# Copying V's transpose on ScalarE, and moving route weights, stores and the tail's first loads earlier

**Trace summary.** How to read it: one execution, slowest core, us unless ns; L and a number is a source line. 1 busy time by engine, 2 the same in 40 slices (tenths; PEclk the granted TensorE clock), 3 DMA queues, 4 the chain that set the end, 5 groups by cost and what they waited for, 6 DMA issues and landing times.

```text
span 590.8 us, 14254 instructions
## 1 busy us (share of the span) xinstructions
PE 557.8 (94%) x4286; PEld 335.0 (57%) x4286; DVE 436.4 (74%) x801; ACT 451.9 (76%) x594; POOL 270.7 (46%) x483
## 2 busy tenths in 40 slices
PE   9778998789999999999999999999999999999994
PEld 4434455455556555565666555565655665555662
DVE  7996996857767676867777676867678676758386
ACT  6579998648787887878787877878786878778541
POOL 1223594325454554445454545444554545445440
PEclk9889999989999999999999999999999999999996
DMA  3972138616566574656566665656565666746442
GB/s 111 338 241 109 31 117 254 180 20 192 173 200 179 174 184 155 145 154 184 152 192 178 196 184 158 153 176 152 147 199 155 200 178 188 191 138 167 82 97 53
DMA packets 124054, 95.66 MB, mean 162 GB/s; under 512 B 78272, under 2 KB 88768, under 8 KB 123456
## 3 DMA queue, kind: packets, MB, share of 16 engines
q1 hardware_dynamic: 122976, 95.26, 56.6%
q10 hardware_dynamic: 1056, 0.13, 0.1%
HBM read 31.26 MB, written 13.76 MB: 76 GB/s over the span
## 4 chain that ended last, share of the span: by engine, by line
PE 62%; DVE 11%; issue 7%; ACT 7%; DMA 6%; SPq 5%; ACTq 0%; DVEq 0%
PE ps_av L1342 19%; PE ps_s L1314 12%; PE ps_x L1362 9%; PE ps_x L1294 7%; PE ps_x L1296 5%; PE ps_x L1295 5%; DMA sums<-raw_sums 3%; ACT wts L579 2%; DMA running_sums<-cum 2%; SPq L310 2%; PE ps_x L1373 2%; ACT sil L598 1%; PE ps_x L1384 1%; DVE qk_parts L895 1%; SPq L433 1%
## 5 line engine op out<-in xcount | busy, mean ns | idle before, releaser
L579 ACT ACTIVATE wts<-ps_s 128x1024 f32<-128x1024 f32 x320 | 311.2, 1033 | 53.4 <-PE ps_s L1314 53.4
L484 POOL TENSOR_SCALAR_AFFINE_SELECT wts<-wts 128x256 f32<-128x256 f32 x256 | 154.3, 625 | 151.5 <-ACT wts L579 151.5
L1342 PE MATMUL ps_av<-wts,v_padded 128*10 128x512 f32 (+3 forms) x2048 | 151.1, 436 | 0.8 <-ACT raw_sums L586 0.8
L1314 PE MATMUL ps_s<-q_stack,k_stack 64*128 64x512 f32 (+3 forms) x1024 | 124.3, 349 | 4.4 <-ACT wts L579 3.5
L1314 PEld LDWEIGHTS ps_s<-q_stack,k_stack 64*128 64x128 f32 x1024 | 79.4, 186 | 71.7 <-ACT wts L579 35.1
L480 POOL TENSOR_SCALAR_AFFINE_SELECT wts<-wts 128x256 f32<-128x256 f32 x128 | 53.2, 416 | 115.8 <-ACT wts L579 115.3
L1342 PEld LDWEIGHTS ps_av<-wts,v_padded 128*10 128x10 f32 x2048 | 50.6, 92 | 78.6 <-issue 68.8
L903 DVE TENSOR_TENSOR sil<-sil,chosen 128x512 f32<-128x512 f32 x56 | 46.6, 832 | 43.3 <-ACT sil L598 43.3
L916 DVE TENSOR_TENSOR sil<-ps_x,sil 128x512 f32<-128x512 f32 x70 | 48.4, 692 | 35.5 <-ACT sil L598 20.1
L586 ACT ACTIVATE raw_sums<-ps_av 128x512 f32<-128x512 f32 x64 | 38.3, 599 | 38.4 <-PE ps_av L1342 35.5
L1294 PE MATMUL ps_x<-xa_hi,w_hi 128*128 128x512 f32 x142 | 61.9, 436 | 2.5 <-DVE sil L916 2.5
(11 more groups left out here) (200 smaller groups left out, 715.9 us busy)
## 6 DMA issues: line engine op xcount, KB each, us to landing
q_stack<-qk_parts SPq DMA_DIRECT2D x96, 256.0 KB, 2.8
k_stack<-qk_parts SPq DMA_DIRECT2D x96, 256.0 KB, 3.0
chosen<-choices SPq DMA_DIRECT2D x30, 256.0 KB, 4.0
sums<-raw_sums SPq DMA_DIRECT2D x64, 72.0 KB
running_sums<-cum SPq DMA_DIRECT2D x16, 256.0 KB, 2.3
num<-sums SPq DMA_DIRECT2D x15, 256.0 KB, 3.7
att<-running_sums SPq DMA_DIRECT2D x15, 256.0 KB, 3.2
rec<-recip SPq DMA_DIRECT2D x15, 256.0 KB, 3.6
```

The lines of the kernel that those rows point to most:

```text
L484: nc.gpsimd.affine_select(out=v, in_=v, pattern=[[0, 2], [1, P]], **keep).then_inc(masked, 1)
L579: nc.scalar.activation(wts[:, g % 2, j, :], ps_s[:, u % 2, :], ACT.Square, bias=1.0, scale=0.25).then_inc(squares_ready, 1)
L1314: last = nc.tensor.matmul(ps_s[:, u % 2, a * S + lo:a * S + lo + S - key * P], k_st[rows, 2 * g + k, key * P:(key + 1) * P], q_st[rows, 2 ...
L1342: last = nc.tensor.matmul(ps_av[32 * j:32 * j + VCOLS, key * P:S], vp[:, key, j * NG + g, :], w, start=(n == 0), stop=(n == 3))
```

**Starting point.**

| what | value |
|---|---|
| median of 3 runs | 595.02 us |
| the profiled execution | 592.52 us, span 590.8 us |
| TensorE matmul busy (PE) | 557.8 us, 94% |
| VectorE busy (DVE) | 436.4 us, 74% |
| ScalarE busy (ACT) | 451.9 us, 76% |
| GpSimd busy (POOL) | 270.7 us, 46% |
| mean granted TensorE clock | 0.984 |

**Computes.**

```python
xn = _layernorm(x)
# attention: q, k = feature_map(xn @ Wq), feature_map(xn @ Wk); v = xn @ Wv
qk = jnp.tril(jnp.einsum('bhsd,bhtd->bhst', q, k))
qkv = jnp.einsum('bhst,bhtv->bhsv', qk, v)
denom = jnp.einsum('bhsd,bhsd->bhs', q, jnp.cumsum(k, axis=2))
att = (qkv / (denom[..., None] + EPS)) @ Wo
# experts: top 2 of 8 by sigmoid scores, one mean weight per expert over all tokens
wmean = (topw * m).sum() / jnp.maximum(cnt, 1)
out = out + jnp.where(sel[:, None], _mlp(xf, ...) * wmean, 0)
return x + att + out + shared_mlp(xn)
```

**Modification.** Six moves. (1) In steps with a projection, the copy of V's transpose (`xv`) is made by ScalarE between the two squares of section 7 instead of by VectorE after `attended`. (2) `route_weights(1)` stands at the end of `choices_of_all` instead of after two hidden tiles of step 2. (3) `running_sums_out(1)` is issued before the stacks of batch 2 and the choices. (4) Batch 14's sums are loaded, its reciprocal taken and its round trip done at the end of step 15, ahead of the tail. (5) The round trip of batch 15 is issued right after its sums are asked for, ahead of the residual loads. (6) In `last_experts` VectorE does batch 14's numerator and attended first, and ScalarE copies `hidden_hi(b, 0)` ahead of `attended_hi(a)`.

```diff
--- before.py
+++ after.py
@@ -335,7 +335,7 @@
                     stacks(i, 1)
                     if not one:
                         running_sums_out(i)
-                if experts:
+                if experts and not is_last(f):
                     sums_in(f)
                 sp.wait_ge(raw_ready, p * NG + NG)
                 sp.sem_inc(turns, 1)
@@ -346,9 +346,11 @@
                     sp.dma_start(xres[:, 0:D], w_down[:, TILES - 1]).then_inc(wd_in, 16)
                     sp.dma_start(xres[:, D:2 * D], w_o).then_inc(late_in, 16)
                 if experts:
-                    if isinstance(i, int) and i == NB:
+                    if is_last(f):
                         sums_in(NB - 1)
-                    reciprocal_round(f)
+                        reciprocal_round(NB - 1)
+                    else:
+                        reciprocal_round(f)
                     residual(f)
                 if experts and not is_last(f):
                     sp.wait_ge(hid_masked, f * (TILES - 1) + TILES - 1)
@@ -356,6 +358,10 @@
                     load_chosen(f + 1)
                     if isinstance(i, int) and i == NB - 1:
                         load_chosen(NB - 1)
+                        sums_in(LAST[0])
+                        reciprocal_round(LAST[0])
+                if one:
+                    running_sums_out(1)
                 if project:
                     stacks(n, 0)
                 if one:
@@ -363,10 +369,8 @@
                     load_chosen(0)
                     sp.wait_ge(xt_ready, NB)
                     sp.dma_start(wd_raw, w_down[:, 0:TILES - 1]).then_inc(wd_in, 16)
-                    running_sums_out(1)
                 if isinstance(i, int) and i == NB:
                     residual(NB - 1)
-                    reciprocal_round(NB - 1)
                 if experts:
                     result_out(f, PIECES)
                 if isinstance(i, int) and i == NB:
@@ -611,6 +615,13 @@
                     act.wait_ge(consts, 3)
                 nc.scalar.activation(vp[:].rearrange("p c h w -> p (c h) w")[:, :, 0:DV],
                                      v_bank(b).rearrange("p (k d) -> p k d", d=DV), ACT.Copy).then_inc(vp_ready, 1)
+
+            def values_turned(b):
+
+                act.wait_ge(vt_ps, b + 1)
+                act.wait_ge(v_ps, b)
+                act.wait_ge(cum_ready, b)
+                nc.scalar.activation(xv[:], vt_bank(b), ACT.Copy).then_inc(xv_ready, 1)
 
             def beside_first(k):
 
@@ -723,8 +734,9 @@
                     squares()
                     sums_out_of_psum(i, 0)
                 elif k == 5:
-                    squares()
+                    square(i, 2 * k)
                     silu(f, 4)
+                    square(i, 2 * k + 1)
                     if project:
                         qk_hi(n, 0)
                         qk_hi(n, 1)
@@ -732,7 +744,10 @@
                     squares()
                     sums_out_of_psum(i, 1)
                 elif k == 7:
-                    squares()
+                    square(i, 2 * k)
+                    if project:
+                        values_turned(n)
+                    square(i, 2 * k + 1)
                     if project:
                         qk_hi(n, 2)
                         qk_hi(n, 3)
@@ -758,8 +773,8 @@
                 silu(b, 0)
                 hidden_hi(a, 4)
                 silu(b, 1)
+                hidden_hi(b, 0)
                 attended_hi(a)
-                hidden_hi(b, 0)
                 silu(b, 2)
                 hidden_hi(b, 1)
                 silu(b, 3)
@@ -1119,6 +1134,7 @@
                 dve.wait_ge(qk_ps, 3 * 4)
                 split_x(3, xb_hi, xb_lo, xb_hi_ready, xb_ready)
                 scan(2)
+                route_weights(1)
 
             def iteration(i, attend, project):
                 f, n = i - LAG, i + 1
@@ -1134,8 +1150,6 @@
 
                 hidden(0)
                 hidden(1)
-                if first:
-                    route_weights(1)
                 reciprocal(f)
                 hidden(2)
                 hidden(3)
@@ -1150,19 +1164,18 @@
                 split_x(f + 1, xa_hi, xa_lo, xa_hi_ready, xa_ready)
                 numerator(f)
                 attended(f)
-                if project:
-                    dve.wait_ge(cum_ready, n)
-                    values_turned(n)
                 att_parts(f)
                 if project:
                     qk_lo(n, 2)
                     qk_lo(n, 3)
                     scan(n)
+                else:
+                    reciprocal(LAST[0])
                 result(f)
 
             def reciprocal(f):
                 landed(f, den_in, last_den_in)
-                if not isinstance(f, int) or f > 0:
+                if not (isinstance(f, int) and f in (0, NB - 1)):
                     dve.wait_ge(recip_out, f * 16)
                 at, to = (last_den, last_denr) if very_last(f) else (den[:], denr[:])
                 nc.vector.scalar_tensor_tensor(at, at, 2 * ATT_EPS, count[:], ALU.add,
@@ -1207,7 +1220,8 @@
             def last_experts():
 
                 a, b = LAST
-                reciprocal(a)
+                numerator(a)
+                attended(a)
                 product(a, 0)
                 product(a, 1)
                 parts(a, 0)
@@ -1219,18 +1233,16 @@
                 parts(a, 3)
                 reciprocal(b)
                 parts(a, 4)
-                numerator(a)
-                attended(a)
                 product(b, 0)
                 product(b, 1)
+                parts(b, 0)
                 att_parts(a)
-                parts(b, 0)
                 numerator(b)
                 parts(b, 1)
                 product(b, 2)
                 attended(b)
+                parts(b, 2)
                 product(b, 3)
-                parts(b, 2)
                 product(b, 4)
                 parts(b, 3)
                 att_parts(b)
```

**Predicted.** TensorE was taken to bound the loop, its matmuls busy for 313.57 of 315 us. Loop 0, head 6.5 and tail 4.0 us made 10.5 us, giving 584.5; predicted 585 us, between 581 and 590, faster by over 1% with 0.82.

**After the run.** New time over old: 0.972, so faster.

The changed kernel takes 578.04 us (median of 4 runs, 577.37 to 579.04) against 594.25 us of the kernel before beside it. The ratio is 0.972, with a 95% interval of 0.9672 to 0.9768, so 13.8 to 19.5 us were won. The span of the profiled execution falls by 14.8 us, from 590.8 to 576.0. The profiled execution of the kernel before, 592.52 us, lies 1.7 us under its median and that of the changed kernel, 577.79 us, 0.3 us under its own, so the traces show 1.4 us less than the medians.

A forecast was written before the change was run, and what follows sets the result against it.

The forecast's parts named there:

- 6.5 for the head: Up to step 2: TensorE's waits for hidden tiles and `xv` mostly go, 3.5 us plus 3.0 us, 6.5 us less.
- 3.5 by the route weights: Step 2: route weights moved into VectorE's idle time before it take back most of TensorE's 3.7 us wait for hidden tiles.
- 3.0 by V's copy: Step 2: down products wait only for the weighed `w_down`, ready at 117.81 us, not for `xv`; they started at 120.9.
- 4.0 for the tail: Tail: batch 14's round trip done beforehand, batch 15's earlier; 4.0 us counted, not the sum, as TensorE and VectorE share what follows.
- I count 0 for the loop: Loop: moving a 0.7 us copy to ScalarE delays one square of twenty by about a microsecond while TensorE has other work.
- The delayed square: Loop: with later `qk_hi` copies it holds TensorE up 1.2 us in each of 13 steps, giving 600 us; slower: chance 0.03.
- batch 15's round trip start 3.9 us earlier: Tail: VectorE's 2.3 us for batch 14 leave the crowded stretch, batch 15's silus and masks move up 2 us.

**Why the prediction was wrong.**

The forecast was 585 us from a sum of 10.5 us: 0 for the loop, 6.5 for the head (3.5 by the route weights, 3.0 by V's copy), 4.0 for the tail. The measured time is 578.04 us, 16.2 us under the kernel before and below the range of 581 to 590. The head is here the time up to VectorE's transpose of batch 0's output, in step 2; the loop is the 12 steps behind it; the tail runs from the transpose of batch 13's output, in step 15, to that of batch 15's.

**The step that failed is "I count 0 for the loop".** The loop's 12 steps gave 5.52 us, from 32.69 to 32.27 us each (the first from 33.03 to 32.15). The cause is a line of the diff that the forecast did not price: in section 5 ScalarE makes `silu(f, 4)` between its two squares. TensorE's `projection(1)` writes the PSUM bank that this silu reads and had been standing (waiting idle) 0.30 us for it in each step, and another 0.10 us passed before its second matmul. With the silu put back behind both squares, and nothing else changed, the step was 32.69 us again, the 12 steps 5.49 us longer, and the kernel took 583.71 us; with this move alone on the kernel before, the step was 32.27 us and the kernel won 4.2 us by the medians. 10.5 + 5.5, less 0.6 for step 15, which has no projection and got longer, is 15.4 us, where the traces differ by 14.8 and the medians by 16.2.

**How it was overlooked.** The forecast took it that matmuls are busy for 313.57 of 315 us of the loop as proof that the loop had nothing to give. The Trainium skill, Perfetto Trace Analysis, in the note at its head, says that matmul busy time is a bad metric for how close a kernel is to the roofline, because matmuls are pipelined. This trace agrees: matmuls last 0.40 us in the records and start every 0.24 us, so of the 0.40 us that a step lost only 0.14 us showed as idle time, and in the same 315 us 2529 matmuls were begun after the change for 2510 before. The loss was to be seen as a distance of 0.54 us between two starts.

**That moving V's copy to ScalarE costs nothing in the loop** was right: with the copy back on VectorE, after `attended`, the steps took the same 32.27 us, though the copy sits between two squares on ScalarE. The delayed square, which the forecast named as the way to 600 us, cost TensorE nothing there. At another place a delayed square did cost: in step 15, which has no projection, the silu between the squares makes TensorE wait for the second square, and the step got 0.6 us longer.

**The head**, 6.5 us forecast and 6.46 between the two traces, agrees in part by luck. The traces' heads are not alike before anything was changed: the store of the routing choices came 1.33 us later in the changed kernel's, and counted from it the head gained 7.8 us. V's copy was mis-sized: with it back on VectorE the head was 4.2 us longer, not 3.0. The stand itself was 3.1 us longer, as forecast; about 1.1 us more passed because TensorE's clock falls to its lower level (granted 0.53 there) for the six down products that follow. The route weights were given 3.5 us, and with them back in step 2 the head was only 2.0 us longer, since only 1.8 us of VectorE were free between the scan (running sum) of batch 2 and the landing of the choices. And that free time exists only because the running sums of batch 1 are stored earlier, a move that the forecast left without a price: with this store back behind the choices, VectorE waited 4.9 us for it and the head was 6.4 us longer; in the kernel before it had waited 4.7 us. The two moves together are worth, as an estimate, 7.8 - 4.2 = 3.6 us, near the 3.5 that the forecast gave to the route weights alone; a kernel with both moves back was not run.

**The tail**, 4.0 us forecast and 3.94 in the profile, agrees by a coincidence of two terms. Up to the transpose of batch 14 the tail fell by 2.25 us (32.98 to 30.73), though with the old tail code another kernel had 32.55. The rest, 3.12 to 1.43 us, goes mostly with the clock: of five other kernels with the same tail one had 1.43 us at the full clock, and four had 2.5 to 2.9 us at a granted clock of 0.50 to 0.59; and some 0.5 us of it are lost again behind the last transpose. The tail's moves alone, on the kernel before, took the time from 594.16 to 592.21 us. Tail and step 15 together were then 2.5 us shorter (36.10 to 33.33, less 0.29), and not the 4.0 of the forecast, which had already taken less than the sum of its terms. The forecast had batch 15's round trip start 3.9 us earlier; counted from batch 13's transpose it started 4.8 us earlier (18.4 us instead of 23.2). But VectorE works without a wait from 561.3 us on, and batch 15's attention, no longer late, waits its turn there. Which of the tail's moves gives how much was not run.

**The main causes together,** in the traces' 14.8 us: the head, 6.5 us, of which V's copy on ScalarE is 4.2 and the early store with the route weights the rest; the silu of tile 4 between the squares, 5.5 us less 0.6; the tail, 3.9 us, about 1 us of which comes with a full clock that no move was shown to cause; less 0.5 us behind the last transpose.

**What to carry to other kernels.**

Where TensorE works through small banks in a ring, look at the distances between starts of its matmuls in one step of the loop, not at its busy share: a stand of 0.3 us, repeated, is one instruction out of place on the engine that empties the bank. Among several reads of banks on ScalarE the one that TensorE comes to first goes first, and whether that holds is to be asked for each step that lacks a part of the loop, as step 15 does. A stand of TensorE of several microseconds can be dearer than its length (here 3.1 us more of stand made 4.2 us), and a store that frees a buffer is worth asking about whenever an engine waits to write that buffer anew (here 4.7 us).

**What the runs showed of the hardware.**

- After TensorE's stands of 3.6 and 4.8 us the granted clock was 0.50 to 0.53 in the stretch of 2.7 to 5 us in which it took up work again, so 1.2 instead of 2.4 GHz, and in the kernel before the down products started 0.43 us apart instead of 0.24. The Trainium skill, TensorE: Matmul & The Clock Gate, Part 1, says that the clock is gated to half rate by how busy the engine has been. The traces agree for the head. Near the end, where the same tail had 1.00 in two kernels and 0.50 to 0.59 in four, no run here shows what decides.
- A matmul that starts after a stand of 0.3 us is followed 0.34 us later, not 0.24, though the clock stays at 1.00. The price of this short stand is the stand and 0.1 us. The same 0.34 us follow the first of these matmuls behind the scores (300.61 and 300.95 us in the changed kernel), so the 0.1 us does not belong to stands alone.
- A VectorE sum and a difference of two SBUF tensors of 128x512 took 1.65 us instead of 0.68 while GpSimd multiplied in SBUF. In the changed kernel's tail, VectorE and GpSimd:

```profile
559.72 1.66 DVE L1205 TENSOR_TENSOR hid_lo<-att,hid_hi 128x512 fp32r<-128x512 f32 x1
561.30 1.65 DVE L1189 TENSOR_TENSOR raw_sums<-raw_sums 128x512 f32<-128x512 f32 x1
562.88 0.68 DVE L941 TENSOR_TENSOR qk_parts<-wts,qk_parts 128x512 fp32r<-128x512 f32 x1
```

```profile
559.41 3.00 POOL L536 TENSOR_TENSOR wts<-wts,xnT 128x512 f32<-128x512 f32 x2 [0.93 <-ACT wts L602]
```

The last VectorE row of the three begins after GpSimd's 562.41 us and is short again. VectorE is not always the one that pays: at 548.8 us in the same kernel a difference took 0.68 us, and the GpSimd multiplication beside it 1.73 us instead of 1.17; in the kernel before, at 560.2 us, the same two took 1.70 and 1.17 us. The Trainium skill, GPSIMD Engine Reference, section 1, Specifications, says that GpSimd's SBUF interfaces are shared with VectorE and contended for by VectorE instructions with two SBUF inputs; the trace agrees. The two VectorE instructions together were 1.94 us longer than without (2 x 0.97); what that costs the tail was not tested.
